# A new head: 125-partition loads in parts of 112 and 13, an earlier place for the first expert's weights, and VF folded inside the first batch

### What does this kernel compute?

```python
q_hk = (hidden_q @ Wq.T).reshape(b, s, H, K)
q_big = einsum('bshk,hkq->bshq', q_hk, w_kc_q)
kv_rope = kv_c * cos[None] + rotate_half(kv_c) * sin[None]
q_r = einsum('bshq,hqr->bhsr', q_big, W_qr)
k_r = einsum('bld,hdr->bhlr', kv_rope, W_kr)
attn = softmax(einsum('bhsr,bhlr->bhsl', q_r, k_r), axis=-1)
ctx_c = einsum('bhsl,bld->bhsd', attn, kv_rope)
ctx_lat = einsum('bhsd,hkd->bshk', ctx_c, w_kc_kv)
x = x + ctx_lat.reshape(b, s, H * K) @ Wo.T
...
# then one shared and 7 routed experts, the 3 best by gate + bias:
# (silu(x @ W1) * (x @ Wg)) @ W2, weighted, added to x
```

### What does the change do?

Loads and copies of 125 partitions (the tables, the keys, V) go in two parts, 112 and 13 partitions. Tables and first keys come ahead of Wq; WoT and Kckv come later, Kckv in a place of its own in `W`; the keys of batches 3 to 7 come after the first expert's weights. The folds run in two halves of four pairs. The queries of batches 0 and 1 are made first (`q_two`), those of the other six later (`q_rest`), between the maxima. Twins and low parts go to other engines: VectorE copies the upper half of `Q_hi`, GpSimd subtracts all low parts. VF is made in batch 0, one pair at each of eight steps.

```diff
+ROW_PARTS = [slice(0, 112), slice(112, KP)]
...
+VF_AT = range(4, 4 + 2 * PAIRS, 2)
...
-FIRST_ORDER = [0, 4, 1, 5, 2, 6, 3]
+FIRST_ORDER = [0, 4, 1, 2, 3, 5, 6]
+HALVES = [range(0, PAIRS // 2), range(PAIRS // 2, PAIRS)]
+FOLDS = [(0, p) for p in range(PAIRS)]
+FOLDS += [(s, p) for part in HALVES for s in (1, 2) for p in part]
+FOLDS += [(s, p) for part in HALVES for s in (3, 4) for p in part]
+REST = BATCH - 2
...
-        Kckv = G[:, 2560:3584].rearrange("p (h c) -> p h c", h=HEADS)
+        Kckv = W[:, 3072:4096].rearrange("p (h c) -> p h c", h=HEADS)
...
-        stage_q = G[:, 3584:7168]
+        stage_two = G[:, 3584:4480].rearrange("p (n b s) -> p n b s", n=PAIRS, b=2)
+        stage_q = G[:, 4480:7168].rearrange("p (n b s) -> p n b s", n=PAIRS, b=REST)
...
+            def keys(b):
+                return ctx[b].rearrange("(p t) c -> p (t c)", p=KP)
+
+            for i, of in enumerate((cos, sin)):
+                for part in ROW_PARTS:
+                    sp.dma_start(cs[part, i, :], of[part]).then_inc(in_cs, 16)
+            for part in ROW_PARTS:
+                sp.dma_start(kv[part, 0, :], keys(0)[part]).then_inc(in_kv0, 16)
             for half, loaded in enumerate(in_wq):
                 for j in range(2):
                     h = PAIRS * j + 4 * half
                     sp.dma_start(Wq[:, h:h + 4], wq[DK * h:DK * (h + 4)].rearrange("(h k) d -> k h d", k=DK)).then_inc(loaded, 16)
-            sp.dma_start(kv[0:KP, 0, :], ctx[0].rearrange("(p t) c -> p (t c)", p=KP)).then_inc(in_kv0, 16)
-            sp.dma_start(cs[:, 0, :], cos).then_inc(in_cs, 16)
-            sp.dma_start(cs[:, 1, :], sin).then_inc(in_cs, 16)
-            sp.dma_start(kv[0:KP, 1, :], ctx[1].rearrange("(p t) c -> p (t c)", p=KP)).then_inc(in_kv1, 16)
-            sp.dma_start(Kckv, kckv).then_inc(in_vfold, 16)
-            sp.dma_start(WoT, wo).then_inc(in_vfold, 16)
+            for part in ROW_PARTS:
+                sp.dma_start(kv[part, 1, :], keys(1)[part]).then_inc(in_kv1, 16)
             def copy_v(n, c):
 
                 b = 2 * n + c
                 sp.wait_ge(rope_ready, b + 1)
                 if c >= 2:
                     sp.wait_ge(pv_done, KT_N * (b - 1))
-                sp.dma_start(V[c % 2][:], roped[:]).then_inc(v_copied, 16)
+                for part in ROW_PARTS:
+                    sp.dma_start(V[c % 2][part], roped[part]).then_inc(v_copied, 16)
 
             copy_v(0, 0)
-            for b in range(2, BATCH):
-                sp.dma_start(kv[0:KP, b, :], ctx[b].rearrange("(p t) c -> p (t c)", p=KP)).then_inc(in_kvs, 16)
+            sp.dma_start(WoT, wo).then_inc(in_vfold, 16)
+            sp.wait_ge(fold_made, FOLDS.index((3, PAIRS - 1)) + 1)
+            sp.dma_start(Kckv, kckv).then_inc(in_vfold, 16)
+            for part in ROW_PARTS:
+                sp.dma_start(kv[part, 2, :], keys(2)[part]).then_inc(in_kv2, 16)
+
...
+            copy_k(0, 0)
+            sp.wait_ge(two_staged, 2)
+            for j in range(2):
+                for to in range(2):
+                    sp.dma_start(Qh[64 * to:64 * to + 64, 1, j], Sh[64 * j:64 * j + 64, 1]).then_inc(q1_spread, 16)
+            copy_v(0, 1)
+            sp.wait_ge(q0_lo_ready, 4)
+            sp.dma_start(Ql[0:64, 0, 1], Sl[64:128, 0]).then_inc(q0_lo_spread, 16)
+            sp.wait_ge(q1_lo_staged, 2)
+            for j in range(2):
+                sp.dma_start(Ql[0:64, 1, j], Sl[64 * j:64 * j + 64, 1]).then_inc(q1_spread, 16)
+            sp.wait_ge(q_staged, PAIRS)
+            for j in range(2):
+                for to in range(2):
+                    sp.dma_start(Qh[64 * to:64 * to + 64, 2:, j], Sh[64 * j:64 * j + 64, 2:]).then_inc(q_spread, 16)
+            load_expert(0, 0)
+            sp.wait_ge(q_lo_staged, PAIRS)
+            for j in range(2):
+                sp.dma_start(Ql[0:64, 2:, j], Sl[64 * j:64 * j + 64, 2:]).then_inc(q_spread, 16)
+            for part in ROW_PARTS:
+                sp.dma_start(kv[part, 3:, :], ctx[3:].rearrange("b (p t) c -> p b (t c)", p=KP)[part]).then_inc(in_kvs, 16)
...
-            sp.wait_ge(q_spread, 6 * 16)
-            sp.wait_ge(vf_ready, PAIRS)
-
...
             def body(n, c):
                 if has_next(n, c) and not first(n, c):
                     copy_v(n, c + 1)
-                load_expert(n, c)
+                if not first(n, c):
+                    load_expert(n, c)
                 if has_next(n, c):
                     copy_k(n, c + 1)
...
+            def low_two(half):
+
+                pool.wait_ge(q0_hi_ready, 2 * (half + 1))
+                pool.wait_ge(q0_hi_twin, 2 * (half + 1))
+                pool.wait_ge(two_staged, half + 1)
+                part = HALVES[half]
+                part = slice(part[0], part[-1] + 1)
+                if half == 1:
+                    pool.wait_ge(rope_ready, 2)
+                for j, to in ((0, Ql[0:64, 0, 0, part]), (1, Sl[64:128, 0, part])):
+                    own = slice(64 * j, 64 * j + 64)
+                    nc.gpsimd.tensor_tensor(to, stage_two[own, part, 0], Qh[own, 0, j, part], ALU.subtract).then_inc(q0_lo_ready, 1)
+                pool.wait_ge(q0_lo_ready, 2 * (half + 1))
+                nc.gpsimd.tensor_tensor(Sl[:, 1, part], stage_two[:, part, 1], Sh[:, 1, part], ALU.subtract).then_inc(q1_lo_staged, 1)
+
+            def low_rest(p):
+                pool.wait_ge(q_staged, p + 1)
+                nc.gpsimd.tensor_tensor(Sl[:, 2:, p], stage_q[:, p], Sh[:, 2:, p], ALU.subtract).then_inc(q_lo_staged, 1)
+
+            low_two(0)
+            pool.wait_ge(in_cs, 64)
+            pool.wait_ge(in_kv1, 32)
             rope(0, 1)
-            for p in range(PAIRS):
-                pool.wait_ge(q_staged, p + 1)
-                part = slice(SEQ * p, SEQ * p + SEQ)
-                hi, lo, q = (v.rearrange("q (b n) -> q b n", b=BATCH)[:, 1:, part] for v in (stage_hi, stage_lo, stage_q))
-                nc.gpsimd.tensor_tensor(lo, q, hi, ALU.subtract).then_inc(q_lo_staged, 1)
+            low_two(1)
+            for p in range(4):
+                low_rest(p)
             low(0, 1)
-            pool.wait_ge(in_kvs, 16 * (BATCH - 2))
+            for p in range(4, PAIRS):
+                low_rest(p)
+            pool.wait_ge(in_kv2, 32)
 
             def body(n, c):
+                if c == 1:
+                    pool.wait_ge(in_kvs, 32)
                 if first(n, c):
                     rope(n, c + 2)
                 for j in range(2):
...
+            def spread_two(half):
+
+                act.wait_ge(two_made, half + 1)
+                part = HALVES[half]
+                part = slice(part[0], part[-1] + 1)
+                for j in range(2):
+                    copy(Qh[0:64, 0, j, part], two(half)[64 * j:64 * j + 64, :, 0], scale=QS).then_inc(q0_hi_ready, 1)
+                copy(stage_two[:, part], two(half), scale=QS)
+                copy(Sh[:, 1, part], two(half)[:, :, 1], scale=QS).then_inc(two_staged, 1)
...
             for p in range(PAIRS):
                 act.wait_ge(q_made, p + 1)
-                of = banks[2 + p % 6]
-                for j in range(2):
-                    for to in range(2):
-                        last = copy(Q_hi[64 * to:64 * to + 64, HALF * j + SEQ * p:HALF * j + SEQ * p + SEQ],
-                                    of[64 * j:64 * j + 64, 0:SEQ], scale=QS)
-                last.then_inc(q0_hi_ready, 1)
-                q, hi = (v.rearrange("q (b n) -> q b n", b=BATCH)[:, :, SEQ * p:SEQ * p + SEQ] for v in (stage_q, stage_hi))
-                of = of[:, 0:TOK].rearrange("q (b s) -> q b s", b=BATCH)
-                copy(q, of, scale=QS).then_inc(q_copied, 1)
-                copy(hi[:, 1:], of[:, 1:], scale=QS).then_inc(q_staged, 1)
-                if p == KT_AFTER:
-                    for i in range(2):
-                        kt(0, 0, i)
-            k_hi(0, 1)
-            for p in range(PAIRS):
+                copy(stage_q[:, p], rest(p), scale=QS)
+                copy(Sh[:, 2:, p], rest(p), scale=QS).then_inc(q_staged, 1)
+                if p == 6:
+                    k_hi(0, 1)
+            def save_vf(p):
                 act.wait_ge(vf_made, p + 1)
-                copy(VF[:, p], VF_BANKS[p % 4][:, 0:DM]).then_inc(vf_ready, 1)
+                copy(VF[:, p], AUX[p % 2][:, 0:DM]).then_inc(vf_ready, 1)
+
...
+                    if first(n, c) and k == 8:
+                        act.wait_ge(q1_lo_staged, 2)
+                    if first(n, c) and k == 10:
+                        act.wait_ge(q_lo_staged, PAIRS)
...
+                    if first(n, c) and k - 1 in VF_AT:
+                        save_vf(VF_AT.index(k - 1))
...
+                if first(n, c) and i == 1:
+                    dve.wait_ge(q_lo_staged, PAIRS)
...
+                if first(n, c) and i == 0:
+                    dve.wait_ge(q_spread, 6 * 16)
...
-            def first_rows(i):
-                for q in range(MXQ):
-                    reduce_chunk(0, 0, MXQ * i + q, MXQ * FIRST_ORDER[i] + q)
```

(294 more changed lines are left out.)

54 lines of the change are left out of this document (10 added, 44 removed).

### What did one profiled run look like?

How to read it: one execution, slowest core, us unless ns; L and a number is a source line. 1 busy time by engine, 2 the same in 40 slices (tenths; PEclk the granted TensorE clock), 3 DMA queues, 4 the chain that set the end, 5 groups by cost and what they waited for, 6 DMA issues and landing times.

```text
span 390.2 us, 6480 instructions
## 1 busy us (share of the span) xinstructions
PE 339.4 (87%) x2034; PEld 193.9 (50%) x2034; DVE 276.3 (71%) x475; ACT 197.8 (51%) x406; POOL 193.6 (50%) x154
## 2 busy tenths in 40 slices
PE   7781769598989889999999969998999999699996
PEld 6650334133434333445443434443335559499995
DVE  0534597259959949977987996997994586265754
ACT  2442836245746626565476464563775554244431
POOL 9100292576559867728947986864546420000000
PEclk9997899699999969999999999999999999899999
DMA  8995346830135331640731732335252703300000
GB/s 211 297 246 166 127 141 166 188 110 0 55 87 17 47 102 6 21 122 20 26 91 49 23 84 57 12 12 142 10 24 74 23 2 13 14 0 2 25 2 24
DMA packets 16350, 27.70 MB, mean 71 GB/s; under 512 B 5114, under 2 KB 11770, under 8 KB 16196
## 3 DMA queue, kind: packets, MB, share of 16 engines
q1 hardware_dynamic: 16324, 27.37, 37.9%
HBM read 17.99 MB, written 0.46 MB: 47 GB/s over the span
## 4 chain that ended last, share of the span: by engine, by line
PE 48%; DVE 20%; DMA 15%; issue 6%; SPq 5%; ACT 3%; POOL 1%; DVEq 0%; ACTq 0%; POOLq 0%
PE bank L951 13%; DVE mx_part L643 8%; PE bank L1058 6%; PE bank L1087 6%; PE bank L926 5%; DMA G<-in_w_exp 5%; PE bank L1088 5%; DVE G L667 5%; DMA cs<-in_sin 4%; PE bank L970 4%; PE bank L1072 4%; DMA Q_hi<-W 3%; DMA recip<-recip_row 2%; SPq L241 2%; DVE Q_lo L717 2%
## 5 line engine op out<-in xcount | busy, mean ns | idle before, releaser
L381 POOL TENSOR_TENSOR G<-G 125x448 f32<-125x448 f32 x96 | 123.9, 1316 | 53.1 <-ACT G L533 53.0
L533 ACT ACTIVATE G<-bank 125x448 f32<-125x448 f32 x192 | 99.6, 544 | 86.7 <-PE bank L1088 82.9
L643 DVE TENSOR_REDUCE mx_part<-bank 128x1 f32<-128x500 f32 x168 | 105.5, 669 | 35.0 <-PE bank L926 34.7
L951 PE MATMUL bank<-G,V 125*64 125x448 f32 x384 | 85.2, 566 | 0.0
L926 PE MATMUL bank<-K_both,Q_hi 128*128 128x500 f16 x168 | 63.0, 386 | 23.6 <-DVE mx_part L643 18.5
L1087 PE MATMUL bank<-Q_hi,K_both 128*125 128x448 f16 (+1 forms) x192 | 71.3, 371 | 2.4 <-ACT G L533 1.2
L1088 PE MATMUL bank<-Q_lo,K_hi 128*125 128x448 f16 (+1 forms) x192 | 68.4, 356 | 0.0
L667 DVE TENSOR_TENSOR G<-G 125x448 f32<-125x448 f32 x64 | 60.2, 962 | 4.7 <-ACT G L533 4.7
L1087 PEld LDWEIGHTS bank<-Q_hi,K_both 128*125 128x125 f16 x192 | 26.3, 137 | 38.8 <-issue 23.5
L926 PEld LDWEIGHTS bank<-K_both,Q_hi 128*128 128x128 f16 (+1 forms) x168 | 16.3, 98 | 58.2 <-DVE mx_part L643 37.9
L356 POOL TENSOR_TENSOR roped<-kv,cs 125x768 f32<-125x768 f32 x7 | 12.6, 1806 | 64.9 <-DMA V<-roped 64.9
(11 more groups left out here) (110 smaller groups left out, 346.3 us busy)
## 6 DMA issues: line engine op xcount, KB each, us to landing
G<-in_w_exp SPq DMA_DIRECT2D x8, 768.0 KB, 8.5
kv<-in_ctx SPq DMA_DIRECT2D x8, 375.0 KB
V<-roped SPq DMA_DIRECT2D x8, 375.0 KB
W<-in_wq SPq DMA_DIRECT2D x4, 512.0 KB, 11.9
W<-in_wo SPq DMA_DIRECT2D x1, 2048.0 KB, 21.1
recip<-recip_row SPq DMA_DIRECT2D x16, 112.0 KB, 7.9
W<-in_kcq SPq DMA_DIRECT2D x2, 768.0 KB, 9.5
K_hi<-K_both SPq DMA_DIRECT2D x8, 187.5 KB, 8.7
```

Of the source, the lines that this page charges most:

```text
L381: nc.gpsimd.tensor_tensor(to, a, Pr[:, (2 * t + j) % RING, :], ALU.add).then_inc(pool_added, 1)
L533: nc.scalar.activation(Pr[:, k % RING, :], ST[k % 3][0:KP, 0:HALF], ACT.Exp, scale=1.0 / QS)\
L643: nc.vector.tensor_reduce(mx_part[:, r, q:q + 1], MX[(c + i) % 2][:, 0:MXC], X_AXIS, ALU.max).then_inc(mx_read, 1)
L951: last = nc.tensor.matmul(PV[64 * j:64 * j + 64, 0:HALF], V[c % 2][:, t, :], Pr[:, (2 * t + j) % RING, :], start=(t == 0), stop=(t == KT_N ...
```

### How long did it take before?

| what | us |
|---|---|
| median of three runs | 390.68 |
| profiled execution's own time | 392.02 |
| its span | 390.2 |
| TensorE busy in the span | 339.4 (87%) |
| VectorE busy | 276.3 (71%) |
| ScalarE busy | 197.8 (51%) |
| GpSimd busy | 193.6 (50%) |

### What happened to the run time?

The kernel now needs 3.2% less time.

The changed kernel takes 379.11 us (median of four runs, 377.20 to 381.06) against 390.87 us: ratio 0.9683, interval 0.9640 to 0.9727.

A forecast was written before the change was run, and what follows sets the result against it. The prediction took loads and VectorE to bound the kernel up to its first scores, TensorE the other batches and experts. Batch 0 about 17 us earlier, less 4 us for VF, gave about -13 us: 377 us, range 370 to 384.

The forecast's parts named there:

- Nothing is gained in the other seven batches: Batches after batch 0, and the experts: bounded by TensorE, so no gain was forecast there.
- such transfers used five of sixteen engines: Loads of keys and tables leaving 125 partitions: DMA share 0.31 from 40 to 50 us, as if five of sixteen engines worked.
- About 17 us earlier: Head and batch 0: batch 0 should reach its fourth step near 57 us instead of 73.8.
- some 8 were forecast: First keys' transposes in the head: begin near 30 us instead of 38.53, some 8 us earlier, through faster, earlier loads.
- 4 us less were forecast: VectorE at the row maxima: low parts moved to GpSimd save about 8 us; added copies give some 4 us back.
- the forecast 4.7 us: Query spread for batch 1: starts before the maxima end, so TensorE's wait of 4.7 us is gone.
- Tables ahead of Wq: Head: tables and keys load first, helping transposes begin some 8 us earlier; Wq lands about 4 us later.
- Taking the subtractions for the queries' low parts from VectorE: Row maxima in the head: GpSimd takes the low parts, about 8 us less on VectorE.
- The charge of 4 us for VF: Batch 0: the VF fold, 5.0 us of TensorE, moves in where TensorE is already busy; 4 us charged.

### Why the time was right and two of its steps were wrong

I forecast 377 us: batch 0 at its fourth step 17 us earlier, 4 us of it lost again to VF (the output weights, folded on the chip), and nothing gained elsewhere. 379.11 us was measured, 11.8 us less than before. In the two profiles, whose spans differ by 14.8 us, batch 0 gets to its fifth step 8.3 us earlier, the rest of batch 0 loses 3.0 us, batches 1 to 6 gain 10.7 us, and batch 7 with the experts loses 1.2 us. Two terms missed, by 8.7 and 10.7 us in opposite directions; that the total came out close was luck.

**The main cause: copies and loads of 125 partitions in parts of 112 and 13, the copies of V first.** V is the rotated keys, which a DMA copies for the last product of each batch. With only the copies of V put in parts, the kernel before fell from 390.88 to 377.76 us; with only these copies made whole again, the changed kernel lost 9.1 of its 12.4 us (by the ratios to the kernel before). With all transfers of 125 partitions in parts, and the old order kept, 367.24 us were measured. So parts are worth 23.6 us, and everything else in the change costs 11.9 us.

**"Nothing is gained in the other seven batches" was the step that failed.** I took TensorE for the bound of these batches (it was busy for 163.83 of 174 us there, 94%) and left the copies of V out of the sum, though the diff splits them too. Batches 1 to 6 went from 189.4 to 178.7 us. Of these 10.7 us, 7.2 are idle time of TensorE (15.1 us before, 7.9 after) and 3.5 are busy time, at a mean granted clock of 0.98 before and 1.00 after. The trace before shows two routes by which a slow copy of V held TensorE:

- The rotation of the next keys waits for the copy of V from the same buffer. GpSimd stood 20.5 us for it in five batches, so its sums came late, and VectorE's work behind them. GpSimd's sums are on the chain of waits at 213.5 to 221.6 us, ahead of a TensorE wait of 2.6 us. With the copies in parts, GpSimd's wait is 0.6 us.
- The weights of the next expert are loaded behind the copy in the same queue. ScalarE stood 10.4 us for them, and 2.3 us after the change. In batches 1 and 6 this load is on the chain for 9.7 us each. In batch 1, VectorE got its share of the weights at 114.70 us and worked on without a marked pause to TensorE's longest wait for a row maximum, 2.8 us, at the end of which TensorE's clock stood at 0.50 until 143 us.

Both routes start at the copies of V, and both shrink when only these go in parts; how much each one carries was not separated.

**That such transfers used five of sixteen engines was right.** The DMA share stood at 0.31 and 126 GB/s from 40 to 50 us before, while keys of 125 partitions were loaded. The Trainium skill, "DMA: Bandwidth & Descriptors", section "Why a DMA increments its semaphore by 16 and not by 1", says that a transfer uses the largest number of engines, up to 16, that divides the slowest dimension of both its sides; by that, 125 partitions get 5, 112 get 16 and 13 get 13 (an estimate from that page). The trace agrees: 5 of 16 is 0.31, and in the old order with all these transfers in parts the share from 30 to 40 us stood at 1.00, with 312 GB/s.

**"About 17 us earlier" at the fourth step of batch 0 was the other miss.** The scores of the fifth step start at 66.30 us, where they started at 74.63: 8.3 us. By the terms of the forecast: the first keys are transposed 5.5 us earlier (some 8 were forecast); from there to the end of the row maxima it takes 29.4 us instead of 28.0 (4 us less were forecast); from there to the fifth step 3.9 us instead of 8.1, so 4.2 of the forecast 4.7 us. The term that failed is the one in the middle.

The old order with all transfers in parts shows what the new one is worth. Its first row maximum starts at 37.56 us, that of the changed kernel at 37.00 us; from there to the last one's end it takes 20.5 us, the changed kernel 24.1 us, and VF is already made in the first and not in the second. Three things show in the traces:

- Tables ahead of Wq (the query weights) bring nothing forward. In the changed kernel VectorE comes to the rotation at 27.01 us with no wait for a table; in the old order with parts it starts at 27.21. But the folds that need Wq start at 26.59 us, where the old order with parts ran them from 19.48 us on, while it waited for the keys. Ahead of them TensorE stood 4.1 us for ScalarE, and the clock was 0.50 from 17.5 to 30 us. With the square root that ScalarE was busy with moved behind other work, 376.39 us were measured, not clear of 379.11, and the head ended no earlier: TensorE then waited for Wq until 26.19 us.
- Taking the subtractions for the queries' low parts from VectorE did not shorten the maxima. Eight of the 21 are paced by TensorE now: a row and a pair's product every 1.34 us, where VectorE's maximum takes 0.67 us. With half of each product left out these rows came every 0.78 us once the clock was at 1.00.
- Two short copies of the upper halves of the queries took 0.21 us each for the first half of the pairs, but one of the second two took 1.85 us, just while GpSimd ran a sum of the rotation, which began 0.02 us earlier:

VectorE, then GpSimd, in the changed kernel:

```profile
36.31 0.21 DVE L796 COPY Q_hi<-Q_hi 64x224 f16<-64x224 f16 x1 [0.17 <-ACT Q_hi L470]
...
42.64 2.23 DVE L796 COPY Q_hi<-Q_hi 64x224 f16<-64x224 f16 x2 [1.29 <-ACT Q_hi L470]
```

```profile
43.00 1.80 POOL L395 TENSOR_TENSOR roped<-roped,rot 125x768 f32<-125x768 f32 x1
```

TensorE idles 3.09 us there until the next row. The Trainium skill, "SBUF — State Buffer", section "Who interferes with whom", says that VectorE's copies can need a port pair that GpSimd shares, and that whoever issues first blocks the other for the whole instruction; the trace agrees, with 1.85 us against 0.21. No run moved GpSimd's sum away, so the collision is read from the trace alone.

**The charge of 4 us for VF was about right.** Batch 0 with VF takes 32.6 us, without it 26.7 us: 5.9 us. With VF made between the last seven row maxima the head grows by 4.9 us, but 2.4 of them lie ahead of the first maximum, before any VF product; the maxima themselves take 2.7 us longer, and the last of them come every 0.90 us instead of every 0.60. So the place in batch 0 costs some 3 us by the traces and 3.5 us by the medians (375.65 against 379.11 us), though the intervals touch.

**What stays open:** of the 11.9 us that the rest of the change costs, the profiles place 5.9 us in batch 0 and 3.2 us in the head; how much of it each part of the new order owns (load order, halves of folds, copies of the upper halves) was not isolated. The earlier place of the first expert's weights was not tried by itself.

### What carries over to other kernels?

Look at the partition count of every transfer, inside the loop as well as in the head: here 125 partitions held the DMA share at 0.31, about five of sixteen engines, and two transfers instead of one were a cheap cure. Ask, too, what stands behind a slow transfer: the buffer it reads from, and the next transfer in its queue. Undo a change in parts before keeping all of it: here the few lines on the copies of V brought as much as the whole change, all transfers in parts brought 23.6 us, and the long reordering gave half of that back. Before taking work from one engine, check that the other one that shares the stage is not just behind it.

### What was not expected of the hardware?

The copies of V, which none of my terms held, set 10.7 us in six batches: each held one buffer some 4 us longer in five batches (20.5 us in all), and delayed the load behind it in the queue. And a TensorE wait of 2.8 us in the middle of a busy batch ended at a granted clock of 0.50, which stayed for more than five microseconds: eight products with V took 3.26 us there and 1.72 us at 1.00. So this wait cost more than its own length; another of 2.6 us, at 230.9 to 233.5 us, left the clock at 1.00.
